# Loading the second attention pass: queries copied on the chip, rows behind the row biases, queries and codes during V

## The edit

The second pass's channels are loaded into one slot and copied by ScalarE to the other three in step 1 of pass 0. Its rows are issued after the last row bias load of pass 0 has landed, instead of in V. Its queries and the codes of one of the two heads of the second key buffer are issued early in V; the codes of the other head are issued behind the rows. The counters of the semaphores follow.

```diff
 def copies_before(l, n):
-    return (SET - 1) * ((PASSES[0] - 2) * l + n - 2)
+    return (SET - 1) * ((PASSES[0] - 1) * l + n - 1)
...
             engine.wait_ge(row_ready, PASSES[0] * l + n + 1)
-            if n < 2:
-                engine.wait_ge(v_dead, CT * l + 2 * (e + 1))
+            if n == 0:
+                engine.wait_ge(v_dead, CT * l + 2)
             else:
                 engine.wait_ge(ring_copied, copies_before(l, n + 1))
...
-            def load_score_codes(i):
-                for e in range(2):
+            def load_score_codes(i, es=range(2)):
+                for e in es:
                     sp.dma_start(K1[i][e][1:P:2, :].bitcast(F32), score_code_dram).then_inc(score_codes[i], 16)
...
                 dst = ring.bitcast(F32)[:, SET * e:SET * (e + 1), :]
-                if n > 1:
+                if n > 0:
                     sp.wait_ge(ring_copied, copies_before(l, n) + (2, 3)[i])
-                elif i == 0:
+                else:
                     rows = high_queries(l, n).rearrange("r (v s) -> r v s", v=1)
-                    sp.dma_start(dst[CHANNELS], rows.to_broadcast([HD, SET, S])).then_inc(set_loaded[e][0], 16)
+                    sp.dma_start(dst[CHANNELS, BB * i:BB * (i + 1), :], rows.to_broadcast([HD, BB, S])).then_inc(set_loaded[e][i], 16)
...
                 load_keys(0)
+                sp.wait_ge(mt_done, 2 * CT * (l + 1))
+                load_q2(l, 1)
+                load_score_codes(1, range(1))
                 sp.wait_ge(v_done, (CT - 1) * l + 4)
                 load_qm(l, 1)
...
                 sp.wait_ge(v_dead, CT * l + 4)
+                load_channels(l, 1)
+
+                sp.wait_ge(bias_loaded[0][1], 16 * use_of(l, 0))
                 for i in range(2):
                     load_set_part(l, 1, i)
-
                 sp.wait_ge(v_dead, CT * (l + 1))
-                load_q2(l, 1)
-                load_score_codes(1)
-
-                sp.wait_ge(bias_loaded[0][1], 16 * use_of(l, 0))
+                load_score_codes(1, range(1, 2))
                 if l == 0:
                     sp.wait_ge(max_done, steps_before(l, 1) + STEPS // 2)
...
                 if u in (0, 2):
-                    pe.wait_ge(set_loaded[i][u // 2], 32 * use_of(l, n) + (0 if u else 16 * (l + 1)))
+                    pe.wait_ge(set_loaded[i][u // 2], 32 * use_of(l, n) + (0 if i else 16 * (l + 1)))
...
                 if i == 0:
-                    act.wait_ge(channels_loaded, 16 * ((PASSES[0] - 2) * l + n - 1))
+                    act.wait_ge(channels_loaded, 16 * ((PASSES[0] - 1) * l + n))
...
                     for i in COPIES_AT.get(u, ()):
                         copy_channels(l, of, i)
+                if n == 0 and u == LATE:
+                    for i in range(SET - 1):
+                        copy_channels(l, 1, i)
                 if u == LATE and n + 1 < PASSES[l]:
                     row_out(l, n + 1)
```

## The computation

```
qkv = x @ Wqkv (+ b);  q, k, v per head (12 heads of 64 channels, S = 32*32 tokens)
rel_h = einsum('bhwc,hkc->bhwk', q, Rh);  rel_w = einsum('bhwc,wkc->bhwk', q, Rw)
bias = rel_h[..., :, None] + rel_w[..., None, :]
attn = softmax(scale * q @ k.T + bias)
x = x + (attn @ v) @ Wproj + bproj
x: (4, 32, 32, 768) float32; every input and output float32
```

## Where the time went without the edit

| what | before |
|---|---|
| time, median of 3 (lowest to highest) | 773.87 us (773.63 to 774.9) |
| profiled execution: its time / span of its slowest core | 772.48 us / 770.7 us |
| TensorE (PE) busy | 741.2 us, 96% of the span |
| VectorE / ScalarE / GpSimd busy | 472.2 / 327.9 / 224.8 us |
| chain that ended last | PE 89%, DMA 4%, VectorE 3%, issue 2% |
| PE's waits for R<-r_scratch at L711 | 4.5 us in 2 waits |
| SyncE's issues, layer 0: broadcast load and rows of pass 1 | 181.00 to 184.19 us, 5 issues |
| SyncE's issues, layer 0: queries and codes of pass 1 | 188.54 to 190.83 us, 3 issues |
| GpSimd's row bias loads of pass 0, issued | 191.10 and 193.49 us (layer 0), 622.57 and 624.95 us (layer 1) |
| landing of a 256 KB Kmax load | 5.58 us at 200.14, 3.6 us at 630.73 (queues empty) |
| one copy on ScalarE, 128x1024 | 1.03 us |

### Its profile

One profiled execution on the slowest core, in us unless ns is written; L12 is line 12 of the kernel. 1 busy time (PEld: TensorE's weight loads), 2 busy tenths in 40 slices (PEclk: granted clock), 3 DMA queues, 4 the chain that ended last, 5 costly groups with the idle time before them and its releaser, 6 DMA issues.

```text
span 770.7 us, 9282 instructions; the slowest of 8 cores (764.3 to 770.7 us)
## 1 busy us (share of the span) xinstructions
PE 741.2 (96%) x3482; PEld 507.0 (66%) x3482; DVE 472.2 (61%) x522; ACT 327.9 (43%) x437; POOL 224.8 (29%) x149
## 2 busy tenths in 40 slices
PE   2999999999899999999999899999999989999988
PEld 1788888889455555555544687788888955555446
DVE  4766733036588888888867654965200657887773
ACT  1532534112466666666568210633411046666730
POOL 0212133000444444444444030231310024444410
PEclk9999999999999999999999999999999999999999
DMA  8298599748855675466444542196865679766422
GB/s 248 70 236 270 157 268 310 207 163 192 246 165 164 165 192 160 158 192 146 158 122 141 176 165 84 39 240 215 269 204 179 159 234 303 230 212 166 137 95 83
DMA packets 62237, 141.00 MB, mean 183 GB/s; under 512 B 10320, under 2 KB 28880, under 8 KB 60240
## 3 DMA queue, kind: packets, MB, share of 16 engines
q1 hardware_dynamic: 57584, 135.38, 60.1%
q0 software_dynamic: 2880, 4.87, 2.3%
q10 hardware_dynamic: 1728, 0.15, 0.2%
HBM read 105.47 MB, written 35.13 MB: 182 GB/s over the span
## 4 chain that ended last, share of the span: by engine, by line
PE 89%; DMA 4%; DVE 3%; issue 2%; POOL 1%; ACT 1%; SPq 0%; DVEq 0%; ACTq 0%; POOLq 0%
PE ps L724 15%; PE ps L652 15%; PE ps L654 15%; PE ps L653 15%; PE ps L692 10%; PE ps L711 8%; PE ps L714 8%; DMA R<-r_scratch 2%; PE ps L804 2%; DMA attn<-in_x 1%; PE ps L738 1%; DMA Kmax<-k_scratch 1%; PE ps L772 0%; DVE accs L1152 0%; POOL accs L1394 0%
## 5 line engine op out<-in xcount | busy, mean ns | idle before, releaser
L1133 DVE TENSOR_REDUCE nmax<-ps 128x1 f32<-128x1024 f32 x144 | 175.9, 1224 | 138.1 <-PE ps L692 137.9
L965 ACT ACTIVATE R_float<-ps 128x1024 f32<-128x1024 f32 x144 | 142.1, 1023 | 124.8 <-PE ps L714 124.8
L652 PE MATMUL ps<-R 128*128 128x512 f32 (+1 forms) x456 | 169.8, 372 | 6.2 <-DVE R L1200 5.7
L654 PE MATMUL ps<-R 128*128 128x512 f32 (+1 forms) x456 | 168.5, 370 | 0.0
L653 PE MATMUL ps<-R 128*128 128x512 f32 (+1 forms) x456 | 168.3, 369 | 0.0
L724 PE MATMUL ps<-R_float,images 128*64 128x512 f32 x576 | 139.3, 605 | 0.0
L1394 POOL TENSOR_TENSOR accs<-accs,R_float 128x1024 f32<-128x1024 f32 x34 | 82.5, 2427 | 92.8 <-DVE accs L1152 92.8
L652 PEld LDWEIGHTS ps<-R 128*128 128x128 f32 x456 | 86.6, 190 | 27.9 <-DVE R L1200 6.5
L692 PE MATMUL ps<-Kmax,R 128*128 128x512 f32 x288 | 97.0, 419 | 0.1
L711 PE MATMUL ps<-R 128*128 128x512 f32 x288 | 92.3, 401 | 4.5 <-DMA R<-r_scratch 4.5
L653 PEld LDWEIGHTS ps<-R 128*128 128x128 f32 x456 | 86.6, 190 | 15.1
(11 more groups left out here) (72 smaller groups left out, 773.9 us busy)
## 6 DMA issues: line engine op xcount, KB each, us to landing
wraw<-in_wqkv SPq DMA_DIRECT2D x18, 768.0 KB, 8.4
R<-r_scratch SPq DMA_DIRECT2D x54, 256.0 KB, 4.2
k_scratch<-R SPq DMA_DIRECT2D x12, 1024.0 KB, 6.6
R<-k_scratch SPq DMA_DIRECT2D x24, 512.0 KB, 7.6
R<-q_scratch SPq DMA_DIRECT2D x18, 512.0 KB, 6.6
R<-q_scratch SPq DMA_DIRECT2D x32, 256.0 KB, 5.0
q_scratch<-R SPq DMA_DIRECT2D x12, 512.0 KB, 10.2
r_scratch<-R SPq DMA_DIRECT2D x24, 256.0 KB, 7.2
```

The lines of the kernel that those rows point to most:

```text
L652: pe.matmul(out, a[0], b[0], start=first, stop=False)
L654: return pe.matmul(out, a[1], b[0], start=False, stop=last)
L965: act.activation(probs[u], D(u % 2), ACT.Exp, scale=SCALE).then_inc(probs_ready, 1)
L1133: dve.tensor_reduce(nmax[:, n % 2, j:j + 1], D(1) if spare and j % 2 else D(2), AX_X, ALU.max, negate=True).then_inc(max_taken, 1)
```

## Timing with the edit

Slower: a run takes 1.1% more time than it did.

The change makes the kernel slower: 782.83 us against 774.18 us of the kernel before in the same call (medians), a ratio of 1.0108 (95% interval 1.0092 to 1.0124), 8.7 us. The prediction was 771.8 us, 768.6 to 775.0.

The account below looks back on a forecast made before the run. The prediction took TensorE to bound the kernel, idle only at hand-overs. From 773.9 us it took 1.1 us for layer 0 and 1.0 us for layer 1, giving 771.8 us, range 768.6 to 775.0.

Parts of the forecast that it names:

- the waits for the row biases go: At both hand-overs from V to the first pass: biases land in about 4 us, so waits of 2.50 and 1.97 us go.
- when the key tile is issued: Layer 0, first pass: Kmax is issued near 200.5 us, after four row loads and one code load taking 3.0 us.
- how long the queue takes for the 1 MB: Layer 0: Kmax behind 1 MB at 250 GB/s lands near 204.6 us, TensorE ready at 203.0; gain 1.1 us.
- strongest case for a slower kernel: At 200 GB/s Kmax, keys and next channel load come 2 us later; ScalarE, blocked at a copy, holds exponentials: 775.8 us.
- layer 1, by the same rate and by a wait put at nothing: Layer 1, second pair's keys: 2.8 MB from 630.3 at some 290 GB/s land near 639.9, wanted at 637.6; gain 1.0 us.
- the clock was counted only on the side of the gain: Layer 1, after the row-bias wait: the granted clock's fall (0.76) goes, returning 1.3 us.

## Afterwards

### Why the prediction was wrong

**The main cause of the 8.7 us.** The change takes 1 MB per layer, the bias rows of the second pass (0.75 MB) and the codes of one head, out of V, the stage of V's projection, where SyncE's queue has time, and puts it right behind the last row biases of the first pass, where the queue has none. The next key tile of the maxima (Kmax), the second pair's keys and the third pass's queries all stand behind it and are wanted soon: the key tile 6.5 us after the first row load was issued (203.78 less 197.29), layer 1's keys 10.7 us after the last row biases had landed (640.22 less 629.52, in the kernel with Kmax issued ahead of the rows). With everything else of the change in place but ScalarE's copies, the kernel took 780.06 us; with the rows and that half of the codes back in V as well, 769.79 us. That difference of 10.3 us is the cause, shown. It is more than the loss, because the rest of the change is a gain: with only the second pass's queries and half of its codes loaded early, and the first pass's broadcast load cut in two, the kernel is at 0.9954 of before (0.9938 to 0.9969).

**Held: the waits for the row biases go.** The prediction expected their loads to land in about 4 us and both waits of 2.50 and 1.97 us to vanish. On the slowest core the two loads of layer 0 landed in 2.6 and 2.4 us (7.5 and 6.6 before), and 1.0 us of waits for loads of rows is left over the whole kernel.

**Right in the number by luck: when the key tile is issued.** Near 200.5 us was forecast; it was 200.52. But the first score tile stands 0.88 us later here (189.70 against 188.82), since the first load took 15.0 us instead of 14.1. Counted from that tile the key tile went out 0.9 us sooner than reckoned. The last biases landed in 2.4 us instead of 4, and the rows were then released at 197.25 by ScalarE's second copy and not by the biases (issued 194.37, landed 196.8), a wait of 0.5 us that the sum overlooked. The loss does not hang on it: without the copies the rows went out at 196.47 us and TensorE waited 8.1 us for Kmax all the same.

**Failed: how long the queue takes for the 1 MB.** That Kmax, issued behind 1 MB, lands near 204.6 at 250 GB/s is the step that broke. The rows ran at 133 GB/s with the DMA engines 93% busy, and Kmax landed at 200.52 + 8.43 = 208.95, 8.43 us after its issue where 4.1 were reckoned. TensorE was ready at 203.8, as forecast once the 0.88 us are added to its 203.0, and waited 5.22 us instead of 1.6. The nearest rate among its rows, 266 GB/s, is of a stretch of before in which other loads ran among the rows; the engines were as busy there (1.02), so their share gave no warning. In its strongest case for a slower kernel the prediction took 200 GB/s, still half as fast again as the slowest core had. The kernel before had a slower stretch to warn of this, 182 GB/s at a share of 0.96, while the same rows and the fourfold query load were under way:

```profile
187.00:189.00 2.00, 2.00 (x16) 1.91 (x15) 1.23 (x1) 0.45 (x1) 0.00 (x0) 1.00 0.96 182
```

The Trainium skill, "DMA: Bandwidth & Descriptors", section "Queues, rings and completion order", says that on each DMA engine "descriptors are consumed in ring order". The trace agrees: behind the rows Kmax took 8.43 us from issue to landing, and 3.0 us where it was issued ahead of them.

**Failed: layer 1, by the same rate and by a wait put at nothing.** The sum let the keys land 9.6 us after 630.3 at 290 GB/s, above the 266 and 252 of its rows; at the 250 of layer 0 it would have shown no gain. Measured, they landed 15.6 us after the first row load (632.28 to 647.9). And the sum had no wait for Kmax here: on the slowest core TensorE waited 3.10 us for it and 0.40 for the keys. On other cores the keys cost more, up to 4.37 us. Gains of 1.1 and 1.0 us were forecast, and the two stretches grew by 4.88 and 3.00.

**Failed: the clock was counted only on the side of the gain.** The prediction took back 1.3 us of a slow stretch of before, and charged nothing for the waits it expected itself. After the wait of 5.22 us the granted clock was 0.50, the lower level of 1.2 GHz, up to 214 us, and the same instructions took 5.60 instead of 2.99 us; in layer 1 3.0 us were lost so, 5.6 us in all. Waits of 5.2 + 3.1 + 0.4 and clock of 5.6 make 14.3 us on the slowest core, against waits of 2.5 + 2.0, 0.3 for Kmax and clock of 1.3 before, 6.1 us. So the waits grew by 3.9 us and the clock's cost by 4.3. Their sum of 8.2 us agrees with the 7.9 us by which the two stretches grew. Not every wait is followed by it: after the 2.50 us of before in layer 0 the clock stayed at 1.00, and after the 1.97 us of layer 1 it fell. The Trainium skill, "TensorE: Matmul & The Clock Gate", section "HAM oscillation — how this bites in real kernels", describes waits for DMA that leave the work behind them throttled. This trace shows it with 1.22 us for a pair of tiles of maxima that takes 0.62 to 0.74 us otherwise.

**Not the cause: Kmax's place alone.** At first sight of the changed kernel's trace only this load stands wrong. With Kmax issued ahead of the rows its waits went, and the kernel still took 781.42 us: TensorE waited 6.4 us for the keys in layer 1 and 2.3 us for ScalarE, held up by the next queries, in layer 0. With the codes alone moved ahead it took 780.08 us, a ratio of 1.0099 to before. The rows have to leave the hand-over; the order behind them only chose who waits.

**Part of the cause is open.** With the rows left out and the same bytes read from the codes' scratch instead, the kernel took 778.04 us, against 782.04 with bytes from the queries' scratch and 773.84 for the kernel before in the same call. So about half of the loss hangs on the source of the loads, and why is not known.

### What to carry to other kernels

Before a load is moved behind another, add up all that then stands behind it and when each is wanted: a queue in order has one slack, that of its tightest follower, and putting that one first only hands the wait to the next. Take the rate for it from a stretch in which that very load runs alone, or from the slowest one in which it takes part, and put down for each wait on a tuned TensorE the half-clock stretch that may come after it. Test parts of a bundled change by themselves: here the early loads, with the first pass's broadcast cut in two, were worth 3.6 us, and the bundle cost 8.7.

### What was not expected of the hardware

- The DMA share did not tell the rate. At 0.93 to 1.03 of share the same core's queue moved 133 GB/s with the rows and 386 GB/s with codes and keys.
- With the destinations of 32 and 16 partitions unchanged, the source moved the rate from 133 GB/s (the rows' scratch) to 219 (the codes' scratch). Loads into 64 partitions, from the queries' scratch, ran at 145 GB/s.
- A row bias load of 128 KB, issued by GpSimd, took 7.5 and 6.6 us in the kernel before, where the DMA engines were full (266 GB/s, share 1.02), and 2.6 and 2.4 us in the changed one (33 GB/s, share 0.10).
